# Score rows of a graph attention block: turned so that the rows of one score are neighbours, in four transfers, with an own order of items

**Profile.** The page is one execution under the profiler, slowest core; times in us unless marked ns, Lnnn a source line. Parts: engine busy times, 40 slices in busy tenths (PEclk is TensorE's granted clock), DMA queues, the critical chain, the costliest instruction groups (busy, mean ns, idle before and its releaser), DMA issues.

```text
span 732.5 us, 13986 instructions
## 1 busy us (share of the span) xinstructions
PE 711.8 (97%) x4674; PEld 641.3 (88%) x4674; DVE 647.8 (88%) x1908; ACT 596.1 (81%) x1345; POOL 140.9 (19%) x248
## 2 busy tenths in 40 slices
PE   7999999999999999999999999999999999999986
PEld 4888989998988989799898899899998898988975
DVE  4978888999888999889899898899988899878998
ACT  4876886978969699696988969798896978987754
POOL 2102011123140420404112141211313021020020
PEclk9999999999999999999999999999999999999999
DMA  8110104213543233614444234622355323365212
GB/s 253 47 30 1 54 5 115 62 57 62 168 120 84 64 91 109 144 58 89 115 113 110 68 60 128 160 59 59 59 163 132 81 62 70 102 153 108 59 30 59
DMA packets 88967, 65.26 MB, mean 89 GB/s; under 512 B 4800, under 2 KB 83008, under 8 KB 88896
## 3 DMA queue, kind: packets, MB, share of 16 engines
q1 hardware_dynamic: 84432, 49.20, 23.7%
q0 software_dynamic: 4032, 14.68, 10.9%
q10 hardware_dynamic: 432, 0.48, 0.3%
HBM read 41.11 MB, written 8.56 MB: 68 GB/s over the span
## 4 chain that ended last, share of the span: by engine, by line
PE 40%; DVE 23%; ACT 16%; SPq 8%; DMA 6%; issue 4%; POOL 3%; DVEq 0%; POOLq 0%
SPq L966 7%; ACT gates_a L637 4%; PE ps_a L513 4%; PE ps_a L525 4%; DMA x_norm_a<-in_x 4%; PE ps_a L514 4%; ACT hn_b L606 3%; ACT gates_b L637 3%; PE ps_b L513 3%; PE ps_b L525 3%; PE ps_b L514 3%; PE ps_b L538 2%; PE ps_b L452 2%; PE ps_b L539 2%; PE ps_b L546 2%
## 5 line engine op out<-in xcount | busy, mean ns | idle before, releaser
L637 ACT ACTIVATE gates_a<-ps_a,bias 128x256 f32<-128x256 f32 (+2 forms) x312 | 156.9, 564 | 34.3 <-PE ps_a L546 25.6
L637 ACT ACTIVATE gates_b<-ps_b,bias 128x256 f32<-128x256 f32 (+2 forms) x312 | 158.4, 564 | 26.1 <-PE ps_b L546 23.0
L513 PE MATMUL ps_a<-h_hi_a,W_hi 128*128 128x256 f32 (+2 forms) x312 | 106.9, 356 | 0.1
L513 PE MATMUL ps_b<-h_hi_b,W_hi 128*128 128x256 f32 (+2 forms) x312 | 104.5, 347 | 1.2 <-DVE xo_b L861 0.6
L514 PE MATMUL ps_b<-h_hi_b,W_lo 128*128 128x256 f32 (+2 forms) x312 | 99.0, 329 | 0.0
L514 PE MATMUL ps_a<-h_hi_a,W_lo 128*128 128x256 f32 (+2 forms) x312 | 98.4, 328 | 0.0
L525 PE MATMUL ps_b<-h_lo_b,W_hi 128*128 128x256 f32 (+2 forms) x312 | 73.1, 330 | 0.0
L525 PE MATMUL ps_a<-h_lo_a,W_hi 128*128 128x256 f32 (+2 forms) x312 | 72.9, 329 | 0.0
L538 PE MATMUL ps_b<-t_hi_b,W_hi 128*128 128x256 f32 (+2 forms) x192 | 64.4, 341 | 4.8 <-DVE t_hi_b L797 4.8
L513 PEld LDWEIGHTS ps_b<-h_hi_b,W_hi 128*128 128x128 f32 x312 | 58.9, 189 | 8.4 <-DVE h_lo_b L749 1.2
L513 PEld LDWEIGHTS ps_a<-h_hi_a,W_hi 128*128 128x128 f32 x312 | 58.9, 189 | 7.9 <-issue 2.1
(11 more groups left out here) (179 smaller groups left out, 1792.9 us busy)
## 6 DMA issues: line engine op xcount, KB each, us to landing
x_res_b<-in_x SPq DMA_DIRECT2D x8, 512.0 KB, 7.3
x_res_a<-in_x SPq DMA_DIRECT2D x8, 512.0 KB, 6.4
x_norm_b<-in_x SPq DMA_DIRECT2D x7, 512.0 KB, 5.9
x_norm_a<-in_x SPq DMA_DIRECT2D x7, 512.0 KB, 5.3
hn_b<-maskT SPq DMA_DIRECT2D x7, 512.0 KB, 3.6
hT_b<-mask SPq DMA_DIRECT2D x7, 512.0 KB, 3.6
hT_b<-score_rows POOLq DMA_DIRECT2D x7, 512.0 KB, 7.1
hn_b<-score_rows POOLq DMA_DIRECT2D x7, 512.0 KB, 5.3
```

Of the source, the lines that this page charges most:

```text
L513: mm(ps, W_hi[:, p - 1, 0, c], x_hi, start=True, stop=False)
L637: nc.scalar.activation(S.gate[scratch(k)][:, gate, 0:w], S.ps[b.bank][:, 0:w], ACT.Tanh, bias=bias[:, c:c + 1], scale=1.0 if gate == G els ...
```

**Old kernel.**

| | before |
|---|---|
| median of the timed runs | 734.3 us (732.06 to 736.8) |
| the profiled execution | 734.34 us, span 732.5 us |
| granted TensorE clock, mean | 0.994 |
| TensorE busy (products) | 711.8 us, 97% |
| TensorE weight loads | 641.3 us, 88% |
| VectorE busy | 647.8 us, 88% |
| ScalarE busy | 596.1 us, 81% |
| GpSimd busy | 140.9 us, 19% |
| chain that ended last, by engine | PE 40%, DVE 23%, ACT 16%, SPq 8%, DMA 6% |

**Computes.**

```python
h = relu(layernorm(x))
h = relu(adj @ (h @ Wg0 + bg0)); h = relu(adj @ (h @ Wg1 + bg1))
for p in range(1, 5):                  # LSTM over windows of p steps; its last state
    h[:, p-1::p] = lstm_last(Wih[p-1], Whh[p-1], bih[p-1], bhh[p-1], windows(h, p))
x = x + h
Wh = relu(layernorm(x)) @ W
s1, s2 = Wh @ a[:128], Wh @ a[128:]
e = leaky(s1[:, :, None] + s2[:, None, :])          # alpha = 0.2
e = where(adj == 0, -inf, e)
x = x + softmax(e, axis=-1) @ Wh
```

**Modification.**

`turn.0` now reads the 32 columns with the score as the outer and the batch as the inner index, so that after the transpose, in each block of 32 partitions, the 8 rows of s1 stand next to each other and the 8 rows of s2 behind them. `rows.0` writes those sixteen rows of a block in one transfer: four transfers per group where there were eight, each of which took every fourth partition of a block. GpSimd waits for 64 counts where it waited for 128. The tables START, LOOP and END, and the turns in which the two streams are merged, are another order of the same items (both tables of the loop below; those of the start and the end are changed in the same way and left out, as are the turns).

```diff
 LOOP = {
-    "A": """U.0 m.0-1 m.1-1 m.2-1 m.4-1 m.6-1 U.1 m.3-1 H.0 m.5-1 n.0+1 m.8-1 m.7-1 n.1+1 M.0 H.1 R.0 r.0 V.0-1 M.1
-        g.0 R.1 r.1 i.0 g.1 t.0 i.1 o.0 o.1 t.1 w.0 m.9-1 h.0 add.0-1 w.1 l.0 W.0-1 h.1 l.1 g.2 o.2 V.1-1 n.2+1
-        i.2 t.2 x.3 w.2 h.2 l.2 g.3 n.4+1 q.3 f.3 W.1-1 i.3 add.1-1 c.3 W.2-1 t.3 o.3 n.3+1 w.3 turn.0-1 h.3 l.3
-        g.4 rows.0-1 i.4 o.4 mask.0-1 t.4 w.4 h.4 x.5 l.4 g.5 q.5 n.5+1 f.5 i.5 c.5 n.6+1 o.5 mask.2-1 t.5 x.6
-        w.5 h.5 l.5 g.6 top.0-1 q.6 f.6 i.6 o.6 c.6 t.6 w.6 n.7+1 h.6 l.6 g.7 top.1-1 o.7 i.7 t.7 w.7 turn.1-1
-        h.7 x.8 mask.1-1 tops.0-1 l.7 g.8 q.8 f.8 o.8 i.8 c.8 leaky.0-1 x.9 t.8 w.8 h.8 l.8 sub.0-1 leaky.1-1
-        g.9 f.9 o.9 q.9 i.9 c.9 t.9 w.9 exp.0-1 h.9 l.9 x.10 sub.1-1 g.10 q.10 mask.3-1 exp.1-1 f.10 i.10 o.10
-        c.10 t.10 n.8+1 out.0-1 w.10 out.1-1 out.2-1 store.0-1 n.9+1 load.0+2 T.0 T.1 res.0+1""".split(),
-    "B": """h.4 n.0+1 l.4 n.1+1 g.5 f.5 q.5 o.5 i.5 x.6 c.5 t.5 w.5 mask.0-1 h.5 l.5 g.6 q.6 f.6 o.6 mask.1-1 n.4+1
-        i.6 c.6 n.6+1 t.6 w.6 h.6 l.6 g.7 top.0-1 i.7 o.7 t.7 mask.2-1 add.0-1 top.1-1 w.7 turn.1-1 h.7 l.7 x.8
-        o.8 g.8 tops.0-1 q.8 add.1-1 f.8 i.8 c.8 t.8 leaky.0-1 x.9 n.2+1 w.8 h.8 l.8 sub.0-1 q.9 g.9 exp.0-1
-        n.8+1 i.9 f.9 mask.3-1 n.3+1 c.9 o.9 t.9 out.0-1 leaky.1-1 n.5+1 w.9 h.9 sub.1-1 n.7+1 l.9 U.0+1 x.10
-        g.10 exp.1-1 q.10 n.9+1 i.10 o.10 H.0+1 f.10 out.1-1 c.10 t.10 M.0+1 out.2-1 U.1+1 w.10 T.0 T.1 m.0 m.1
-        R.0+1 m.4 m.6 H.1+1 r.0+1 m.2 m.8 M.1+1 R.1+1 r.1+1 g.0+1 g.1+1 i.0+1 m.3 t.0+1 o.0+1 o.1+1 i.1+1 t.1+1
-        w.0+1 w.1+1 h.0+1 load.0+2 l.0+1 h.1+1 l.1+1 V.0 g.2+1 o.2+1 res.0+1 m.5 m.7 i.2+1 t.2+1 w.2+1 m.9 h.2+1
-        store.0-1 l.2+1 x.3+1 g.3+1 q.3+1 o.3+1 V.1 f.3+1 i.3+1 c.3+1 t.3+1 w.3+1 W.0 W.1 h.3+1 W.2 l.3+1 turn.0
-        rows.0 g.4+1 o.4+1 i.4+1 t.4+1 w.4+1 x.5+1""".split(),
+    "A": """U.0 m.0-1 m.1-1 m.2-1 U.1 m.4-1 m.6-1 H.0 m.8-1 H.1 m.3-1 M.0 n.0+1 m.5-1 m.7-1 n.1+1 R.0 V.0-1 r.0 M.1
+        add.0-1 g.0 R.1 r.1 i.0 g.1 o.1 t.0 o.0 i.1 w.0 add.1-1 t.1 m.9-1 w.1 h.0 h.1 l.0 W.0-1 l.1 g.2 o.2 i.2
+        V.1-1 n.2+1 t.2 n.4+1 w.2 n.3+1 h.2 l.2 x.3 g.3 q.3 o.3 W.1-1 f.3 W.2-1 i.3 c.3 n.5+1 turn.0-1 rows.0-1
+        t.3 w.3 h.3 mask.0-1 l.3 g.4 n.6+1 i.4 o.4 t.4 w.4 h.4 l.4 x.5 g.5 mask.2-1 f.5 o.5 mask.1-1 q.5 i.5 c.5
+        t.5 w.5 h.5 x.6 l.5 g.6 q.6 f.6 top.0-1 i.6 o.6 c.6 t.6 mask.3-1 w.6 h.6 l.6 g.7 top.1-1 turn.1-1
+        tops.0-1 o.7 i.7 t.7 w.7 h.7 x.8 l.7 g.8 q.8 f.8 o.8 leaky.0-1 leaky.1-1 x.9 i.8 sub.0-1 c.8 t.8 w.8 h.8
+        l.8 g.9 q.9 i.9 n.7+1 f.9 c.9 o.9 sub.1-1 t.9 exp.0-1 w.9 x.10 h.9 l.9 g.10 f.10 o.10 q.10 exp.1-1 i.10
+        c.10 t.10 n.8+1 out.0-1 w.10 out.1-1 n.9+1 out.2-1 store.0-1 T.0 load.0+2 T.1 res.0+1""".split(),
+    "B": """mask.0-1 h.4 l.4 n.0+1 g.5 f.5 q.5 mask.1-1 i.5 add.0-1 o.5 c.5 t.5 w.5 h.5 n.1+1 l.5 x.6 n.4+1 mask.2-1
+        g.6 q.6 f.6 o.6 i.6 c.6 t.6 w.6 leaky.0-1 h.6 l.6 top.0-1 g.7 o.7 i.7 top.1-1 t.7 w.7 turn.1-1 h.7 x.8
+        l.7 tops.0-1 q.8 g.8 n.6+1 o.8 f.8 i.8 c.8 x.9 t.8 w.8 h.8 l.8 sub.0-1 q.9 add.1-1 g.9 leaky.1-1 o.9
+        exp.0-1 n.8+1 n.2+1 f.9 n.3+1 i.9 sub.1-1 n.5+1 c.9 out.0-1 t.9 U.0+1 x.10 exp.1-1 w.9 h.9 n.7+1 l.9
+        g.10 o.10 n.9+1 q.10 f.10 out.1-1 i.10 c.10 H.0+1 t.10 w.10 U.1+1 out.2-1 T.0 m.0 H.1+1 T.1 m.1 m.4 m.6
+        M.0+1 m.8 M.1+1 R.0+1 m.2 m.3 R.1+1 r.0+1 r.1+1 g.0+1 g.1+1 i.0+1 t.0+1 res.0+1 store.0-1 i.1+1 t.1+1
+        o.0+1 o.1+1 w.0+1 h.0+1 m.5 w.1+1 h.1+1 V.0 l.0+1 l.1+1 m.7 g.2+1 i.2+1 o.2+1 t.2+1 m.9 w.2+1 x.3+1
+        h.2+1 l.2+1 g.3+1 q.3+1 o.3+1 f.3+1 V.1 i.3+1 c.3+1 t.3+1 w.3+1 W.0 h.3+1 W.1 W.2 l.3+1 mask.3-1 turn.0
+        o.4+1 g.4+1 load.0+2 rows.0 i.4+1 t.4+1 w.4+1 x.5+1""".split(),
 }
...
@@ -805,7 +805,8 @@
                     dve.wait_ge(S.top_ready, 2 * g + 2)
                     nc.vector.transpose(S.turned[:, :], S.top[:, :]).then_inc(S.turned_tops, 1)
                     return
-                nc.vector.transpose(S.turned[:, :], S.WhX[:, :, 0:QUARTER // GB]).then_inc(S.turned_ready, 1)
+                nc.vector.transpose(S.turned[:, :], S.WhX[:, :, 0:QUARTER // GB].rearrange("p b c -> p c b"))\
+                    .then_inc(S.turned_ready, 1)
             elif kind == "add":
                 s = by_batch(half(S.prob, k), BB)
                 first = S.WhX[:, k * BB:(k + 1) * BB, S1:S1 + 1].to_broadcast([P, BB, P])
@@ -927,7 +928,7 @@
                 pool_norm(pool, S.norm[1], g, k)
             elif kind == "mask" and k in (0, 2):
 
-                pool.wait_ge(S.rows_out, (g + 1) * 128)
+                pool.wait_ge(S.rows_out, (g + 1) * 64)
                 rows, score, prefilled, came = ((S.others, S2, S.others_masked, S.others_in) if k == 0 else
                                                 (S.prob, S1, S.masked, S.rows_in))
                 pool.wait_ge(prefilled, (g + 1) * 16)
@@ -961,10 +962,9 @@
             sp.wait_ge(S.turned_ready, g + 1)
             sp.dma_start(by_batch(S.others[:, :]), mask[:, :].unsqueeze(1).to_broadcast([P, GB, P]))\
                 .then_inc(S.others_masked, 16)
-            for n in (S1, S2):
-                for r in range(0, P, QUARTER):
-                    sp.dma_start(to[n, :, r:r + QUARTER], S.turned[r + n:r + QUARTER:QUARTER // GB, :])\
-                        .then_inc(there, 16)
+            scores = score_rows[S.s, 0:2].rearrange("n b t -> (n b) t")
+            for r in range(0, P, QUARTER):
+                sp.dma_start(scores[:, r:r + QUARTER], S.turned[r:r + 2 * GB, :]).then_inc(there, 16)
 
         def spread_tops(sp, S, g):
             to, there = score_rows[S.s, 2], S.tops_out
```

More of the change, by code:

```diff
@@ L69 @@
 START = {
[L70 to L85, removed]
+    "A": """n.0 n.1 n.4 n.2 n.6 n.3 n.8 n.5 n.7 n.9 U.0 H.0 U.1 M.0 H.1 R.0 M.1 r.0 load.0+1 n.0+1 g.0 i.0 n.1+1 R.1
+        r.1 o.0 t.0 n.4+1 g.1 w.0 i.1 h.0 n.2+1 o.1 n.6+1 t.1 n.3+1 w.1 h.1 l.0 l.1 n.5+1 n.8+1 g.2 o.2 i.2 t.2
+        w.2 h.2 x.3 l.2 g.3 f.3 q.3 i.3 c.3 o.3 t.3 w.3 h.3 n.7+1 l.3 o.4 g.4 i.4 t.4 w.4 x.5 h.4 n.9+1 l.4 q.5
+        g.5 o.5 i.5 f.5 c.5 t.5 w.5 x.6 h.5 l.5 g.6 f.6 q.6 o.6 i.6 c.6 t.6 w.6 h.6 l.6 g.7 o.7 i.7 t.7 w.7 h.7
+        x.8 l.7 g.8 q.8 o.8 x.9 i.8 f.8 load.0+2 c.8 t.8 w.8 h.8 l.8 q.9 g.9 o.9 f.9 i.9 c.9 t.9 w.9 x.10 h.9
+        l.9 g.10 q.10 i.10 f.10 c.10 t.10 o.10 w.10 T.0 T.1 res.0+1""".split(),
@@ new lines @@
+    "B": """n.0 n.1 n.4 n.6 n.8 bias.0 bias.4 bias.2 n.2 n.3 n.5 bias.1 U.0 n.7 bias.3 n.9 H.0 U.1 M.0 H.1 split.1
+        R.0 load.0+1 M.1 r.0 g.0 n.0+1 n.1+1 R.1 n.2+1 n.3+1 i.0 r.1 o.0 n.4+1 t.0 n.6+1 w.0 split.2 h.0 g.1 i.1
+        o.1 l.0 t.1 w.1 h.1 l.1 n.8+1 split.3 n.5+1 n.7+1 g.2 o.2 i.2 t.2 w.2 h.2 x.3 l.2 n.9+1 split.4 g.3 q.3
+        o.3 f.3 i.3 load.0+2 c.3 t.3 U.0+1 w.3 h.3 l.3 H.0+1 g.4 o.4 i.4 t.4 U.1+1 w.4 h.4 x.5 l.4 g.5 q.5 o.5
+        f.5 i.5 c.5 t.5 w.5 x.6 h.5 l.5 g.6 f.6 q.6 i.6 c.6 t.6 o.6 w.6 h.6 l.6 g.7 M.0+1 i.7 t.7 o.7 H.1+1 w.7
+        h.7 l.7 x.8 g.8 f.8 q.8 o.8 i.8 c.8 M.1+1 t.8 x.9 w.8 h.8 l.8 q.9 o.9 g.9 i.9 x.10 f.9 c.9 t.9 w.9 h.9
+        l.9 g.10 o.10 q.10 R.0+1 f.10 i.10 c.10 R.1+1 t.10 r.0+1 w.10 r.1+1 T.0 T.1 m.0 g.0+1 g.1+1 m.1 i.0+1
+        i.1+1 t.0+1 m.4 t.1+1 o.0+1 o.1+1 w.0+1 m.6 w.1+1 m.2 h.0+1 h.1+1 m.8 l.0+1 l.1+1 m.3 g.2+1 V.0 m.5
+        o.2+1 i.2+1 t.2+1 m.7 m.9 x.3+1 w.2+1 h.2+1 l.2+1 g.3+1 q.3+1 f.3+1 o.3+1 i.3+1 W.0 res.0+1 c.3+1 t.3+1
+        V.1 w.3+1 h.3+1 l.3+1 W.1 g.4+1 o.4+1 i.4+1 W.2 turn.0 t.4+1 x.5+1 w.4+1 rows.0""".split(),
@@ L105 @@
 }
 END = {
[L107 to L121, removed]
-}
@@ L123 @@
[L123 to L130, removed]
@@ L131 @@
-END_TURNS = ("BAABAABAAAAABBAAAABAABABAABAABBABBBBAAAAAABBBAAAAAAAAABBBAAAAABBBBBAAAABBBBAAABBABABBBAABAAAAABBABAB"
-             "BABABBABAAAABAAAAAABAABBBAAABBABAABAAAAAABABBABAABBBABAABBAABBBAAABABBABBAAAABAAAABABAAABBAAABABABAA"
-             "AAABBAAABABAAABAAAABAAABBBBABAAAAAAAABAABBAABAABAABAAABBAABABABBBBAAABBBAAAABAABAAAABBAABBABAAAAA")
+    "A": """U.0 m.0-1 U.1 m.1-1 m.4-1 H.0 m.2-1 m.6-1 m.3-1 m.8-1 m.5-1 M.0 H.1 R.0 r.0 m.7-1 V.0-1 M.1 m.9-1 g.0
+        R.1 o.0 r.1 i.0 V.1-1 t.0 W.0-1 g.1 w.0 o.1 h.0 i.1 l.0 t.1 w.1 add.0-1 h.1 W.1-1 l.1 g.2 o.2 i.2 W.2-1
+        turn.0-1 t.2 rows.0-1 x.3 w.2 h.2 add.1-1 mask.0-1 l.2 g.3 q.3 f.3 mask.2-1 i.3 o.3 c.3 t.3 w.3 h.3 l.3
+        g.4 i.4 o.4 top.0-1 t.4 x.5 w.4 h.4 l.4 top.1-1 g.5 q.5 o.5 turn.1-1 f.5 i.5 c.5 tops.0-1 t.5 w.5
+        mask.1-1 x.6 h.5 leaky.0-1 l.5 g.6 q.6 o.6 f.6 i.6 c.6 t.6 mask.3-1 w.6 h.6 l.6 g.7 sub.0-1 i.7 o.7 t.7
+        x.8 w.7 h.7 leaky.1-1 l.7 g.8 sub.1-1 f.8 q.8 o.8 exp.0-1 i.8 c.8 x.9 t.8 w.8 exp.1-1 h.8 l.8 g.9 f.9
+        q.9 i.9 o.9 c.9 t.9 x.10 w.9 h.9 l.9 g.10 q.10 f.10 i.10 o.10 out.0-1 c.10 out.1-1 t.10 w.10 out.2-1 T.0
+        T.1 m.0 m.1 m.4 m.2 m.3 m.6 store.0-1 m.5 m.8 m.7 m.9 V.0 V.1 W.0 W.1 W.2 S.0 add.0 S.1 leaky.0 add.1
+        top.0 leaky.1 sub.0 exp.0 top.1 sub.1 PT.0 exp.1 out.0 PT.1 out.1 out.2 store.0""".split(),
@@ new lines @@
```

(18 more changed lines are left out.)

**Forecast.** The prediction took TensorE to set the pace mid-kernel. From 734.3 us it subtracted 2.5 us for the shorter wait on x_norm_a, nothing for the new order, giving about 731.5 us, range 723 to 740.

**Outcome.** Slower: a run takes 0.77% more time than it did.

The kernel after takes 738.03 us (median; 736.19 to 741.83), the one before 732.46 us beside it: a ratio of 1.0077, 95% interval 1.0063 to 1.0091. The change makes the kernel 0.8% slower. The forecast was 731.5 us; its range, 723 to 740, holds the time, but the time moved the other way.

The account below looks back on a forecast made before the run.

Parts of the forecast that it names:

- That TensorE sets the pace in the loop: Mid-kernel, 235 to 360 us: TensorE busy 123.24 of 125 us at full clock, only about 1.8 us open.
- The queue time: SyncE's queue: sixteen-row transfers take 1.3 to 2.6 us against 5.7, giving back 3.1 to 4.4 us per spread, 43 to 62 in all.
- The worth of the transfers: VectorE's 9.1 us wait for x_norm_a: half goes, half of that reaches TensorE, some 2.5 us gained.
- The new order: Reordered items on every engine around nearly full TensorE: keeps or moves the gain by a few microseconds either way; larger unknown.
- The route to slower: Broadcasts, leaky and maxima ahead of recurrent steps: 1 us per group pair, 8 us over 8 pairs, 742 us; over 1% slower 0.12.

**Why the prediction was wrong.**

The kernel became slower because the order of items that came with the transfers costs more than the transfers give. The four transfers alone, in the old order, took 723.27 us, 9.2 us less than the 732.45 us of before; the new order on top of them brings the kernel to 738.03 us, 14.8 us more. The new order with the eight old transfers took 763.44 us.

**That TensorE sets the pace in the loop** was right: with the transfers alone it was busy in all of 85.00 us of a period. But the forecast took the time in which TensorE counts as idle for the room that there was, and that was too small a measure. In the six periods of before it was idle for 5.0 us (busy 515.0 of 520.0), and with the transfers alone they were 7.9 us shorter; a product that comes late need not show as idle time.

**The queue time** was right in its mechanism and just outside its size. Each time a group's score rows are written, the four transfers of sixteen neighbouring rows held SyncE's queue for 2.67 us where the eight transfers held it for 5.68: 3.0 us less, where 3.1 to 4.4 were forecast. On such time, the Trainium skill's page "Perfetto Trace Analysis" says under "What 'DMA-bound' means" that the issuing sequencer's profiled window is the generation of descriptors, not the movement of data. The trace agrees in that this time is not the flight: a transfer of stream B's rows held the queue for 0.6 us and landed 2.5 us after its issue (medians of 28). The time goes with more than the number of rows: four transfers of eight neighbouring rows (those of the maxima) took 1.28 us and four of sixteen 2.67, but the same 64 rows in eight transfers, each of every fourth partition, took 5.68.

**The worth of the transfers** was the term that was mis-sized. The forecast took the right path: the load of x_norm_a (stream A's next input) is queued behind the scores, and VectorE waits 9.1 us for it. But it let half of that wait go and half of that half reach TensorE: 2.5 us. By the waits it reached TensorE almost whole: behind it VectorE makes t_hi_b, an operand of stream B's products, which TensorE's weight loads waited for 9.3 us in six, and 1.6 us in six once the load came earlier. The forecast had read the row of the products, 4.8 us behind the same t_hi_b, and not that of the weight loads. Measured worth: 9.2 us, 7.9 of them in the loop. With four spare transfers put in front of that load, 6.3 us of VectorE's wait came back, and about 3.5 us of the time (4.5 us in the loop of the profiled execution); how much of the other gain came from the broadcasts, which also start earlier, stays open. The chain of waits of the kernel before from 379 to 389 us had shown the full passage:

```profile
380.24 5.26 DMA x_norm_a<-in_x
...
385.73 0.27 DVE stats_a L688
386.00 0.42 DVE gates_b L793
...
386.45 0.34 DVE t_hi_b L797
...
386.83 0.42 PE ps_b L538
```

There is no slack between its pieces that could have kept three quarters of the wait from TensorE.

**The new order** was the step that failed. The forecast called it the larger unknown, and then gave it "a few microseconds either way" and none in the sum. It costs 14.8 us, nearly all in the loop: a period is 85.35 us with the transfers in the old order and 87.75 us in the new one. The route to slower that the forecast named, broadcasts and leaky put ahead of recurrent steps at 1 us a period, is part of what happened. ScalarE takes stream B's first leaky (the leaky relu on half of a group's scores) ahead of work of stream A, the first gate and h_hi_a, which A's next products need. The second broadcast of the score rows has not landed then (8.9 us of waiting in six), and TensorE waits 7.2 us in six for h_hi_a. It could be read from the two tables beside the trace: in the old program the leaky stood behind `t.8`, the tanh of LSTM step 8, in the new one behind `w.6`, nearly two steps earlier. In the kernel before, the broadcast and the leaky of the period whose first score transfer starts at 374.03 us were:

```profile
392.29 0.94 POOL L934 DMA_DIRECT2D hn_b<-score_rows  x1 [0.27 <-issue]
...
403.21 1.28 ACT L657 ACTIVATE hn_b<-hn_b,WhX_b 128x128 f32<-128x128 f32 x4
```

That is 18.3 and 29.2 us behind that transfer. In the kernel after ScalarE was ready for the leaky 14.8 us behind it, 14.4 us earlier; the broadcast was issued at 9.4, 8.9 us earlier, and landed at 17.1. With that one item put back behind `t.7` in the new order, the kernel took 734.51 us, 3.5 us less than the whole change; moved early with its broadcast in the old order, the pair cost 5.6 us. The 3.5 us are not the price of that wait alone: with the leaky left in its place and only the second broadcast issued earlier, the kernel took 734.55 us, as little, though each of the two waits fell by only 1.7 us. And in the profiled execution of the kernel after, some 2.3 us are one period in which TensorE's clock fell.

**What stays open** is the rest of the order's cost: 11.2 us between 734.51 and 723.27. It lies in the loop, 1.9 us a period, and no single long wait carries it; TensorE counts as busy for 86.97 us of a period of 87.25, where with the transfers in the old order it did the same work in 85.35. Many small delays of TensorE, the largest repeated one 1.7 us in six behind t_lo_b, fit this, but none was undone by itself.

**Both together are not the sum of the two.** In the old order the transfers are worth 9.2 us, in the new one 25.4 (763.44 less 738.03). The new order puts the users of the rows so close behind them that lateness is waited for: with the old transfers ScalarE's wait for B's rows is 19.7 us instead of 8.9. The lower clock has a part in it, too: in four of the six periods of that run the mean granted clock was 0.96 to 0.98, in the kernel after in one. How much each has was not separated.

**What to carry to other kernels.**

Time a mechanical change apart from the order that comes with it: here the one was worth 1.3% and the other took more than it gave. When a schedule moves a user of a transfer earlier, compare the steps by which it moved with the microseconds by which the data moved, at the in-order engine that takes it, and look at what stands behind it. When a wait lies on an engine just ahead of a full TensorE, follow the chain of waits from it to the product before discounting it, and read the row of the weight loads beside that of the products.

**What the runs showed of the hardware that was not expected.**

A wait of TensorE of some 2 us was followed by a stretch at the lower clock, and so cost more than itself. In the kernel after, busy time around the longest of the six waits, which ended at 397.26 us (columns as above):

```profile
390.00:394.00 4.00, 4.00 (x32) 3.71 (x31) 3.93 (x12) 1.86 (x4) 3.48 (x7) 1.00 0.63 122
394.00:398.00 4.00, 1.93 (x14) 1.63 (x13) 1.60 (x5) 3.70 (x10) 0.20 (x1) 1.00 0.00 0
398.00:402.00 4.00, 4.00 (x13) 3.14 (x13) 3.52 (x10) 3.34 (x7) 0.00 (x0) 0.57 0.01 1
402.00:406.00 4.00, 4.00 (x36) 4.00 (x36) 3.44 (x8) 3.22 (x8) 0.00 (x0) 1.00 0.44 135
```

TensorE was idle for 2.07 us, and in the next 4 us its granted clock was 0.57 on average, which is the lower level, 1.2 GHz, for most of the stretch; a product of 512 columns took 0.23 us ahead of it and 0.43 us in it. That period took 90.0 us, its neighbours 87.6 and 87.8. The other five of these waits, 5.1 us together, were followed by no such stretch. In the new order with the old transfers a wait of 3.0 us was followed by the same: the granted clock was 0.65 from 316 to 320 us and 0.50 from 320 to 324. With the transfers alone the mean granted clock was 1.000, in the new order with the old transfers 0.983. The Trainium skill's page "TensorE: Matmul & The Clock Gate" says under "What's actually happening" that the throttled state is the default and that activity releases it; the trace agrees in that the lower clock came behind idle time and ended while TensorE was busy. It did not come with the idle time: the first products behind it still ran at 0.23 us each for over 1 us.

A second broadcast (512 KB) put right behind a first took 11.17 us from issue to landing, and 7.69 us when it started some 5 us behind it; the medians of seven are 10.3 and 7.1 us. Issued 4.8 us earlier, it landed 1.3 us earlier. And four transfers of sixteen neighbouring rows held SyncE's queue for 2.67 us, four of eight neighbouring rows for 1.28 us, but eight of eight rows that lay four partitions apart for 5.68 us: 0.7 us each instead of 0.3. Whether it is the distance of the rows that doubles it was not tried apart.
